# Value products of the wide query group: three runs in place of four

## The diff under test

`values_due` says which value products TensorE issues at the end of a step. For the wide group (odd q) it issued key tiles 0-1, 2, 3-4 and 5-7 in steps 3, 4, 5 and 6. Now it issues none in step 3, and 0-2, 3-4 and 5-7 in steps 4, 5 and 6. The narrow group is as before, and so is everything else.

```diff
         e = s - LAG - 4
         q, part = e // 4, e % 4
-        if not 0 <= q < self.n // 4 or (q % 2 == 0 and part % 2):
+        if not 0 <= q < self.n // 4 or (part == 0 if q % 2 else part % 2):
             return None, ()
-        return q, (range(0, 2), range(2, 3), range(3, 5), range(5, 8))[part] if q % 2 else (part, part + 1)
+        return q, (None, range(0, 3), range(3, 5), range(5, 8))[part] if q % 2 else (part, part + 1)
```

## What the kernel has to compute

```python
qkv = inputs @ W_qkv                       # split into q, k, v by heads of 64
scores = jnp.einsum('bhqd,bhkd->bhqk', q, k) / math.sqrt(HEAD_DIM)
scores = scores + bias[None]               # first layer only
scores = jnp.where(causal[None, None], scores, -jnp.inf)
attn = jax.nn.softmax(scores, axis=-1)
out = jnp.einsum('bhqk,bhkd->bhqd', attn, v)
out = out.transpose(0, 2, 1, 3).reshape(B, S, Q_DIM)
return out @ W_out
```

## The kernel as it stood

| | us or share |
|---|---|
| median of 3 runs | 1569.62 (1569.52 to 1570.94) |
| profiled execution, own time | 1569.77 |
| span of the profile | 1568.0 |
| granted TensorE clock, mean | 0.974 of full speed |
| PE matmul busy | 1457.2 us, 93% |
| DVE (VectorE) busy | 1145.4 us, 73% |
| ACT (ScalarE) busy | 1089.5 us, 69% |
| POOL (GpSimd) busy | 613.6 us, 39% |
| L484 value matmuls | x2304, 433.7 us, mean 498 ns |
| L592 row maxima on DVE | x768, 549.9 us, mean 754 ns |

### Profiler output for the unedited kernel

The page is one execution under the profiler, slowest core; times in us unless marked ns, Lnnn a source line. Parts: engine busy times, 40 slices in busy tenths (PEclk is TensorE's granted clock), DMA queues, the critical chain, the costliest instruction groups (busy, mean ns, idle before and its releaser), DMA issues. The chain is left out here.

```text
span 1568.0 us, 39035 instructions
## 1 busy us (share of the span) xinstructions
PE 1457.2 (93%) x14462; PEld 982.6 (63%) x14462; DVE 1145.4 (73%) x3007; ACT 1089.5 (69%) x2610; POOL 613.6 (39%) x868
## 2 busy tenths in 40 slices
PE   5899999999999999999999997868999999999993
PEld 4666666666666666666666664555666666666652
DVE  4677777777777777777777775357777777777764
ACT  4777777777777777777777775246777777777753
POOL 2244444444444444444444442013444444444430
PEclk9999999999999999999999998979999999999995
DMA  1000000000000000000000000000000000000000
GB/s 50 5 2 7 6 2 7 7 1 7 7 1 7 7 5 3 6 7 2 7 7 1 4 2 16 1 23 5 1 7 7 2 6 7 2 7 3 1 2 28
DMA packets 19440, 10.99 MB, mean 7 GB/s; under 512 B 7849, under 2 KB 18994, under 8 KB 19250
## 3 DMA queue, kind: packets, MB, share of 16 engines
q1 hardware_dynamic: 19250, 8.47, 2.0%
HBM read 7.41 MB, written 1.05 MB: 5 GB/s over the span
## 5 line engine op out<-in xcount | busy, mean ns | idle before, releaser
L398 POOL TENSOR_SCALAR a_prob<-a_prob,a_recip 128x128 f32<-128x128 f32 (+7 forms) x768 | 564.3, 747 | 834.1 <-DVE a_recip L612 834.1
L536 ACT ACTIVATE a_prob<-a_prob,a_neg_max 128x128 f32<-128x128 f32 (+7 forms) x768 | 592.6, 772 | 144.9 <-DVE a_neg_max L592 138.9
L592 DVE CUSTOM_DVE_ANT_0 a_prob<-scores,a_rel 128x128 f32<-128x128 f32 (+7 forms) x768 | 549.9, 754 | 117.6 <-PE scores L452 112.2
L484 PE MATMUL O<-a_PT,a_V 128*64 128x512 f32 (+3 forms) x2304 | 433.7, 498 | 0.0
L469 PEld LDWEIGHTS TP<-ident,a_prob 64*128 64x128 f32 x4616 | 278.5, 138 | 175.0 <-issue 120.8
L469 PE MATMUL TP<-ident,a_prob 64*128 64x64 f32 x4616 | 367.7, 231 | 19.7 <-ACT a_PT L545 16.7
L452 PE MATMUL scores<-a_Kh,a_Qh 64*128 64x512 f32 (+3 forms) x1152 | 287.2, 393 | 3.9 <-DVE a_Ql L580 2.8
L545 ACT ACTIVATE a_PT<-TP 128x512 f32<-128x512 f32 (+3 forms) x385 | 187.4, 487 | 102.0 <-PE TP L469 57.2
L452 PE MATMUL scores<-a_Kl,a_Qh 64*128 64x512 f32 (+3 forms) x1152 | 257.3, 345 | 0.0
L603 DVE COPY a_PT<-TP 128x512 f32<-128x512 f32 (+3 forms) x384 | 212.7, 554 | 58.5 <-PE TP L469 56.9
L452 PE MATMUL scores<-a_Kh,a_Ql 64*128 64x512 f32 (+3 forms) x1152 | 252.4, 344 | 0.0
(11 more groups left out here) (137 smaller groups left out, 1375.1 us busy)
## 6 DMA issues: line engine op xcount, KB each, us to landing
x<-L_attn_inputs SPq DMA_DIRECT2D x4, 256.0 KB, 4.0
a_raw<-L_attn_W_qkv SPq DMA_DIRECT2D x16, 64.0 KB, 2.1
a_raw<-L_attn_W_qkv SPq DMA_DIRECT2D x32, 32.0 KB, 1.9
a_w_o<-L_attn_W_out SPq DMA_DIRECT2D x16, 64.0 KB, 1.8
out<-x SPq DMA_DIRECT2D x1, 1024.0 KB, 5.9
a_wv<-L_attn_W_qkv SPq DMA_DIRECT2D x1, 512.0 KB, 6.0
a_wv<-L_attn_Wv SPq DMA_DIRECT2D x1, 512.0 KB, 3.6
a_raw<-L_attn_Wq SPq DMA_DIRECT2D x8, 64.0 KB, 2.1
```

The source lines that it names most:

```text
L398: nc.gpsimd.tensor_scalar(p, p, self.recip[:, h, e % 4:e % 4 + 1], 0.0, ALU.mult, ALU.add)\
L484: mm = nc.tensor.matmul(core.O[h * D:(h + 1) * D, lo:512], self.V[:, b * QT + k, j * D:(j + 1) * D], self.PT[g][:, h, k, lo:512], start=(k ...
L536: nc.scalar.activation(p[:, 0:nk], p[:, 0:nk], ACT.Exp, bias=self.neg_max[:, h, e % 4:e % 4 + 1], scale=-1.0, accum_out=self.row_sum[:, h, ...
L592: nc.vector.tensor_tensor_reduce(out=self.prob[h][s % 4][:, 0:nk], in0=core.S[h][:, 0:nk], in1=self.rel[:, SEQ - nk:SEQ], scale=-slope / 8 ...
```

## On the chip

New time over old: 1.0251, so slower.

| | before | after |
|---|---|---|
| median | 1570.28 us (1569.52 to 1572.19, 4 runs) | 1610.13 us (1606.95 to 1612.97, 4 runs) |
| profiled execution, own time | 1569.77 | 1607.63 |
| span of the profile | 1568.0 | 1605.7 |
| granted TensorE clock, mean | 0.974 | 0.976 |

The ratio after to before is 1.0251, with a 95% interval of 1.0224 to 1.0278: slower by 39.85 us between the medians. The span of the profile grew by 37.7 us. The clock explains nothing of the difference between the two profiled executions, as it is no lower after. The single executions do go with it: after the change the two at 0.976 took 1607.63 and 1606.95 us, the two at 0.970 took 1612.97 and 1612.63.

The account below looks back on a forecast made before the run. The prediction took TensorE to bound the attention units: 1.05 us or somewhat less lost in each of 48 units makes 46 to 50 us, 47 with a little recovery, for 1617 us, range 1604 to 1625.

Parts of the forecast that it names:

- What bounds: Attention units: TensorE bounds; its transposes wait 16.7 us for PSUM copies in the whole span, nothing in steps 3 and 4.
- Which wait ends last: Step 4 of a unit: GpSimd normalises the second head by 425.66; VectorE's second maximum, at 426.25, holds the scores last.
- The size in steps 3 and 4: End of step 4: step 5 begins at 430.2 and not 429.15, so 1.05 us lost a unit, or somewhat less.
- The rival with the other sign: Step 4: transposes and scores find their data in time, no stall; the saved run gives 7 us, 1562 us; faster 0.04.
- The step that missed: Later steps of a unit: no TensorE waits by which to win back the 1.05 us lost.
- the room beneath the longer run: After the lengthened value run of step 4: VectorE's next maxima have room beneath it; no size given.
- Its own term for steps 3 and 4: Steps 3 and 4 of all 48 units: 1.05 us lost in each, or somewhat less, 46 to 50 us together.
- its forecast of 47: Whole kernel: 47 us slower, from 46 to 50 us over 48 units with a little recovery; slower 0.92.

## Looking back

### Why the prediction was right, and the one step that missed

The main cause: in step 3 of a unit the value products covered the time from the scores of one query tile, over VectorE's row maximum of both heads, to the scores of the next tile. With them moved to step 4, TensorE has only a few transposes to do in that time, and stalls. Steps 3 and 4 together grew from 5.33 to 6.40 us a unit, where the products' work was the same; with 0.23 us given back in step 5 a unit grew by 0.83 us (28.39 to 29.22). Times 48 units that is 39.8 us, against 39.85 between the medians (1570.28 to 1610.13) and 37.7 between the two profiled executions.

- **What bounds.** The prediction took TensorE as the bound, with no wait in steps 3 and 4 before, and a loss there as a loss of the whole. This held: VectorE, ScalarE and GpSimd are as busy in us after as before, and the unit grew by what TensorE lost. Of TensorE's waits for copies out of PSUM it counted 16.7 us; the rows for the second bank hold 8.0 us more. Both sums are the same after the change, so the forecast did not suffer.
- **Which wait ends last.** It named two, GpSimd's normalising ahead of the transposes and VectorE's second maximum ahead of the scores, and held the second for the last. The runs bear it out in all four combinations. With the maximum of tile 3 made small in 31 of the 48 units, the kernel after took 1598.02 us in place of 1610.13. With the normalising of tile 1 left out in the same units it took 1611.66, so the wait that the profile lists by name (11.5 and 6.3 us in all) was worth nothing by itself. With both edits it took 1587.51; the same two edits on the kernel before took 1571.16, and the kernel before beside it 1570.52. What these edits cut after the change was therefore a wait that the products had covered, and no work of TensorE.
- **The size in steps 3 and 4.** 1.05 us were predicted, with 2.73 us for the run of value products in step 4 (twelve matmul records); 1.07 and 2.73 (406.19 to 408.92) were measured. Merging the runs does save the start of one, 0.15 us; the stall takes 1.22 us (1.07 and that 0.15). The sum has a slip: scores from 426.35 and 1.16 us more give 427.51 for the start of the value run, where 427.45 "at the latest" stands. Measured it is 3.67 us behind the first transposes of step 3, which is 427.49 counted from 423.82, where step 3 began before.
- **The rival with the other sign.** A saving of 7 us with no stall would have needed the maximum to be ready. Leaving the first two products out of the kernel before, with no run made longer, saved 32.6 us and not the 90 us of their work: a step without value products stalls of itself.
- **The step that missed.** "Later steps have no TensorE waits by which to win it back." Step 5 had one. There the second head's scores started 0.33 us behind the first's, at the moment of their maximum (401.48, the maximum ended at 401.42), and no idle row showed it, since the first head's products ran meanwhile. After the change the longer run in step 4 covers that maximum, and step 5 is 0.23 us shorter. The prediction had seen the room beneath the longer run, and not what it was worth. Its own term for steps 3 and 4, 48 x 1.05 = 50 us, less 48 x 0.23 = 11 us gives 39 us, against 40 measured; of those 11 us its forecast of 47 had allowed for 3, so its 1617 us came out 7 us too long. When the first two products were left out and step 4's run stayed short, step 5 stayed at 1.95 us.

Two statements of the Trainium skill bear on this. "Perfetto Trace Analysis", section Optimization Strategy, has one find the gaps between slices on the contended engine and the semaphore that ends them. Here the trace agrees for the kernel after, and the gap of 0.36 us that it names is GpSimd's; but taking that away gained nothing, as the maximum came 0.6 us later than the normalising (404.96 and 404.37). In the kernel before there is no gap in steps 3 and 4 at all; the waits were there and covered.

The Trainium skill, "TensorEngine Tiling (Array Packing)", section Key Properties, states that different tiles of the array can run matmuls in parallel. The trace agrees: the two heads' products start in pairs 0.23 us apart (403.22 behind 402.98), and a single head's come 0.23 us apart as well (401.47 and 401.70 in step 5 before). So a head that is held back costs time, as its products run beside nothing at the end. In step 4 it holds the other head too: the first head's second product stands behind the second head's first in the program, and starts with it, 0.45 us behind its own first (404.57 to 405.02) where 0.31 is usual (402.67 to 402.98).

Not tried: a hole in another step than 3, and three runs that leave step 3 covered.

### What to carry to other kernels

Before moving work within an engine that hardly idles, ask what it covers: for each step, note when the data of the next one is ready and compare it with when the engine gets there without the moved work. Here the slack was 0.7 us (second maximum at 426.25, scores of step 4 at 426.98), less than the 1.87 us taken away. And when several waits lie in the same place, only the one that ends last is worth removing by itself; take them away singly and together to know which, with a control on the kernel that hides them.

### What the runs showed of the hardware that was not expected

The row of TensorE's busy time rose from 1457.2 to 1473.7 us with the same 14462 instructions. A row of two merged records can take a wait into itself: the pair of first scores in step 4 spans 0.94 us with one head held by its maximum, and 0.48 us where that maximum is ready. Each of the two records is 0.47 to 0.50 us long in either case; with one held (starts at 404.57 and 405.01) they hardly lie over each other any more. A wait can thus sit inside a row that looks busy, and is read from the starts. That this accounts for all of the 16.5 us was not shown.

The starts of the two heads' products also need not follow the program's order. In step 5 before, the second head's first product is issued behind the first head's third and fourth, and yet started at 401.48, ahead of them (401.70 and 401.93).
